# Spreading products moved ahead of V's low parts, a seven-step root for batch 0, and U's ScalarE passes put later

**Trace summary.** How to read it: one execution, slowest core, us unless ns; L and a number is a source line. 1 busy time by engine, 2 the same in 40 slices (tenths; PEclk the granted TensorE clock), 3 DMA queues, 4 the chain that set the end, 5 groups by cost and what they waited for, 6 DMA issues and landing times.

```text
span 205.9 us, 3017 instructions
## 1 busy us (share of the span) xinstructions
PE 179.1 (87%) x1110; PEld 105.9 (51%) x1110; DVE 145.1 (70%) x266; ACT 111.2 (54%) x152; POOL 63.5 (31%) x105
## 2 busy tenths in 40 slices
PE   1930457859899999999999999999999999999994
PEld 1300456756885887444785444444444444444443
DVE  1799998699988988889966868992686831006623
ACT  2298787699797633559669368313216801322200
POOL 4478869463475004140036320007132000000000
PEclk9999995799999999999999999999999999999999
DMA  6999998000039710558940058980005793000752
GB/s 214 373 388 389 387 352 147 0 3 0 5 60 122 155 22 3 102 102 161 223 130 0 0 83 171 229 212 23 3 0 98 148 222 146 0 0 15 139 153 105
DMA packets 54357, 26.19 MB, mean 127 GB/s; under 512 B 47045, under 2 KB 47301, under 8 KB 54341
## 3 DMA queue, kind: packets, MB, share of 16 engines
q1 hardware_dynamic: 54336, 25.98, 49.6%
q10 hardware_dynamic: 6, 0.01, 0.0%
HBM read 11.57 MB, written 4.19 MB: 77 GB/s over the span
## 4 chain that ended last, share of the span: by engine, by line
PE 62%; DVE 21%; DMA 5%; issue 3%; ACT 3%; SPq 2%; POOL 1%; DVEq 0%; POOLq 0%
PE prod L1034 16%; PE prod L1038 16%; PE prod L1036 16%; DMA x<-in_x 5%; PE side L1072 4%; PE prod L1064 3%; DVE xq L779 2%; DVE xn L767 2%; DVE amax L712 2%; DVE bn L793 2%; DVE bn L704 2%; DVE x L788 2%; PE side L1162 1%; ACT xn L469 1%; DVE cq L779 1%
## 5 line engine op out<-in xcount | busy, mean ns | idle before, releaser
L415 POOL TENSOR_TENSOR x<-x,tmask 128x512 f32<-128x512 f32 x16 | 19.9, 1273 | 36.4 <-DVE cq L779 36.4
L1034 PE MATMUL prod<-yT,W_hi 128*128 128x256 f16 (+1 forms) x88 | 27.4, 311 | 0.5 <-DVE x L887 0.5
L1036 PE MATMUL prod<-yT,W_hi 128*128 128x256 f16 (+1 forms) x88 | 27.4, 311 | 0.0
L1038 PE MATMUL prod<-yT,W_lo 128*128 128x256 f16 (+1 forms) x88 | 27.4, 311 | 0.0
L1034 PE MATMUL prod<-UT,zT 128*128 128x512 f16 (+1 forms) x64 | 23.8, 372 | 0.0
L1036 PE MATMUL prod<-UT,zT 128*128 128x512 f16 (+1 forms) x64 | 23.8, 372 | 0.0
L1038 PE MATMUL prod<-UT,zT 128*128 128x512 f16 (+1 forms) x64 | 23.8, 372 | 0.0
L1038 PE MATMUL prod<-VT_hi,yT 128*128 128x512 f16 x56 | 21.2, 379 | 0.0
L1036 PE MATMUL prod<-VT_lo,yT 128*128 128x512 f16 x56 | 21.2, 379 | 0.0
L1034 PE MATMUL prod<-VT_hi,yT 128*128 128x512 f16 x56 | 21.2, 379 | 0.0
L555 ACT ACTIVATE hT<-prod,b,wdown 128x512 f32<-128x512 f32 x8 | 6.2, 778 | 26.2 <-PE prod L1038 26.2
(11 more groups left out here) (157 smaller groups left out, 396.3 us busy)
## 6 DMA issues: line engine op xcount, KB each, us to landing
out<-x SPq DMA_DIRECT2D x15, 256.0 KB, 2.4
x<-in_x SPq DMA_DIRECT2D x6, 512.0 KB, 7.1
cx<-in_ctx SPq DMA_DIRECT2D x3, 1024.0 KB, 14.2
cx<-in_ctx SPq DMA_DIRECT2D x2, 512.0 KB, 8.8
hT<-in_L_ffn_W SPq DMA_DIRECT2D x1, 1024.0 KB, 13.0
x<-in_x SPq DMA_DIRECT2D x1, 1024.0 KB, 14.7
yT<-in_L_ffn_V SPq DMA_DIRECT2D x1, 1024.0 KB, 14.0
zT<-in_L_ffn_U SPq DMA_DIRECT2D x4, 256.0 KB, 8.9
```

The lines of the kernel that those rows point to most:

```text
L415: g.tensor_tensor(xt, xt, tmask[:, b, :], ALU.add).then_inc(mask_added, 1)
L1034: mm(dst, a_hi(c), m_hi(c), start=(c == 0), stop=False)
L1036: mm(dst, a_hi(c), m_lo(c), start=False, stop=False)
L1038: last = mm(dst, a_lo(c), m_hi(c), start=False, stop=(c == 3))
```

**Timings so far.**

| what | before |
|---|---|
| time, median of 3 (lowest, highest) | 206.94 us (206.82, 208.67) |
| profiled execution: its time, its span | 207.71 us, 205.9 us |
| TensorE busy | 179.1 us, 87% |
| VectorE busy | 145.1 us, 70% |
| ScalarE busy | 111.2 us, 54% |
| GpSimd busy | 63.5 us, 31% |
| mean granted TensorE clock | 0.983 |

**Computes.**

```python
x_dq = fp8_quant_dequant(layernorm(x));  w_dq = fp8_quant_dequant(ctx)   # scale = 448 / max|.|
x = x + tanh(g_xattn) * (einsum('bmk,bkn->bmn', x_dq, w_dq) + mask)
y = layernorm(x)
h = relu(einsum('bsd,de->bse', y, W1) + b1)
alpha = softmax(einsum('bse,ek->bsk', h, W2) + b2)
vx = einsum('krd,bsd->bskr', V, y);  uvx = einsum('kdr,bskr->bskd', U, vx)
x = x + tanh(g_ffn) * einsum('bsk,bskd->bsd', alpha, uvx)
```

**Change tried.** Both spreads of the maxima move: that of x ahead of all of `rest_of_V`, that of ctx from behind `rest_of_V(3)` to ahead of it. The keep-warm products ahead of them go from 16 to 30, and those ahead of `turn_y` from 100 to 80. The root of batch 0 (both pairs of tiles) is computed from the same guess by one third-order and one Newton step, seven operations, instead of three Newton steps, nine operations. On ScalarE, `U_hi` moves from ahead of `magic_x1(0)` to behind `hi_pair(0)`, and the four passes of `U_scaled` are split in two pairs between the relus.

```diff
-            def U_scaled():
+            def U_scaled(chunks):
                 act.wait_ge(u_hi_ready, 1)
-                for c in range(C):
+                for c in chunks:
                     nc.scalar.activation(U_raw[:, c, :], U_raw[:, c, :], ACT.Copy, scale=wup[:, 2:3])\
                       .then_inc(u_scaled, 1)
...
-            U_hi()
             magic_x1(0)
             norm_pair(0)
             hi_pair(0)
-            U_scaled()
+            U_hi()
             act.wait_ge(small_loaded, 3 * 16)
             act.wait_ge(w1_lo_ready, 1)
             relu_half(0, 0, 0)
+            U_scaled((0, 1))
             relu_half(0, 0, 1)
             magic_x1(1)
+            U_scaled((2, 3))
             relu_half(0, 0, 2)
...
-                for step in range(3):
-                    link(v.tensor_tensor(newt[:, here], guess[:, here], guess[:, here], ALU.mult))
-                    join()
-                    link(v.scalar_tensor_tensor(newt[:, here], newt[:, here], -0.5, ve[:, B, here], ALU.mult, ALU.mult))
-                    join()
-                    dst = rstd[:, B, here] if step == 2 else guess[:, here]
-                    link(v.scalar_tensor_tensor(dst, newt[:, here], 1.5, guess[:, here], ALU.add, ALU.mult))
-                    join()
+                link(v.tensor_tensor(newt[:, here], guess[:, here], guess[:, here], ALU.mult))
+                join()
+                link(v.tensor_tensor(newt[:, here], newt[:, here], ve[:, B, here], ALU.mult))
+                join()
+                link(v.scalar_tensor_tensor(newt[:, here], newt[:, here], -10.0 / 3.0, newt[:, here], ALU.add, ALU.mult))
+                join()
+                link(v.scalar_tensor_tensor(guess[:, here], newt[:, here], 5.0, guess[:, here], ALU.add, ALU.mult))
+                join()
+                link(v.tensor_tensor(newt[:, here], guess[:, here], guess[:, here], ALU.mult))
+                join()
+                link(v.scalar_tensor_tensor(newt[:, here], newt[:, here], -27.0 / 1024.0, ve[:, B, here],
+                                            ALU.mult, ALU.mult))
+                join()
+                link(v.scalar_tensor_tensor(rstd[:, B, here], newt[:, here], 0.5625, guess[:, here], ALU.add, ALU.mult))
+                join()
...
-            keep_warm(G[3], 16)
-            rest_of_V(0)
+            keep_warm(G[3], 30)
             pe.wait_ge(amax_ready[0], 1)
             spread(G[0][:, 0:P], amax2[:, 0:1]).then_inc(amax_spread[0], 1)
-            for c in range(1, C):
+            for c in range(3):
                 rest_of_V(c)
             pe.wait_ge(amax_ready[1], 1)
             spread(G[1][:, 0:P], amax2[:, 1:2]).then_inc(amax_spread[1], 1)
+            rest_of_V(3)
...
-            keep_warm(G[3], 100)
+            keep_warm(G[3], 80)
             turn_y(0)
```

**Estimate beforehand.** VectorE was taken to set the pace from 32 to 58 us, TensorE 98% busy from 102 us. 206.94 - 2.1 (spreads) - 0.4 (root) = 204.4 us with the clock, 205.6 without; predicted 204.6, range 203.9 to 206.0.

**Outcome.** The edit saved 0.88% of the run time.

| | before | after |
|---|---|---|
| time, median of 10 | 207.53 us (206.82 to 208.69) | 205.75 us (204.91 to 206.84) |
| ratio, 95% interval | | 0.9912 (0.9885 to 0.9939) |
| profiled execution: its time, its span | 207.71 us, 205.9 us | 206.23 us, 204.3 us |
| DVE idle for TensorE's spreads | 2.45 us | 0.42 us |
| mean granted TensorE clock, profiled execution | 0.983 | 1.0 |

A forecast was written before the change was run, and what follows sets the result against it.

The forecast's parts named there:

- main term: Scales of x and ctx, near 32 to 40 us: moving both spreads starts scales(1) at 38.05 instead of 40.13, 2.1 us.
- Faster by over 1%: Whole kernel: chance 0.58 of this outcome, against 0.37 for within 1% and 0.05 for slower.
- the gain reaches the end: Behind the scales VectorE is a dense chain and TensorE 98% busy from 102 us, so front gains should reach the end.
- the full 2.1 us needs the clock: At scales(1): 2.1 us if TensorE's clock holds; about 0.9 us if it falls, rest_of_V(2) then ending near 38.9.
- a gap of 3.2 us: Ahead of rest_of_V: 30 keep-warm products leave about 2.6 us idle; a later 3.2 us gap kept clock 1.00; holding 65%.
- The root: Root of batch 0: seven chained operations instead of nine, 0.4 us per pair; the second pair's mostly runs into ScalarE.
- The passes of U: ScalarE, between the relus: U passes still end near 61.4 us, U_hi behind hi_pair is not waited for; no gain counted.
- The rival, a fall of the clock in the gap ahead of turn_y: About 1.2 us gap after 80 keep-warm products: clock falls, costing 3 us, for 208.6 us; slower had chance 0.05.

**Why the prediction was right in its direction and its main term, and where it missed.**

The forecast was 204.6 us, 2.3 us less than 206.94; measured were 1.8 us less (205.75 against 207.53 us, ratio 0.9912). Faster by over 1% had the largest chance, and the ratio fell just short of that. What is said to come "behind the last maximum of x" is counted from the start of that maximum; all positions are read from one profiled execution of each kernel.

**The main cause is the order of the two spreads.** VectorE used to wait 0.64 us and 1.81 us for spreads that stood behind V's low parts in TensorE's list. With both spreads moved and nothing else, 16 keep-warm products kept, the scale of ctx (scales(1)) followed the last maximum of x after 5.98 us instead of 8.11, as after the whole change (5.99), and the kernel took 205.80 instead of 207.25 us (ratio 0.9944, interval 0.9915 to 0.9974). With the second spread moved alone the trace showed 1.24 us of these 2.13 us, and the time 206.29 instead of 207.53 us (ratio 0.9952); the other 0.89 us needs the first spread moved too. That the gain reaches the end was right too: behind scales(1) VectorE's chain is dense, and TensorE is busy for 99.62 of the last 102 us; of 2.12 us at the scales and 0.39 us at the root, the trace shows 2.5 us at the end.

**Too strict: that the full 2.1 us needs the clock.** The prediction gave 2.1 us if the granted clock held and 0.9 us if it fell, because the third of V's low parts, rest_of_V(2), would then end near 38.9 us. The clock fell in two traces with both spreads moved, with that order alone (0.62 over 32.5 to 37 us) and with the whole change less ScalarE's new order (0.65 over the same stretch), and both had all of the gain: rest_of_V(2) ended at 37.6 and 37.5 us, close to the second maximum at 37.5 and 37.2. These falls lasted from about 33.1 to 36.5 and from 32.2 to 35.6 us, against 31.6 to 38.4 us in the trace of before; the prediction took one trace's fall for a fixed one. A fall as long as that one does matter. With the second spread moved alone the clock was at 0.50 from 30.9 to 37.7 us, and rest_of_V(2) ended 6.72 us behind the start of the last maximum of x, against 5.5 and 5.7 us in those two traces. With both moved and such a fall it would end near 6.6 us (an estimate: its three parts took 6.25 us without the spread between them, and with both spreads moved they start 0.37 us behind that maximum), 1.0 us after the second maximum, and about 1.1 of the 2.1 us would be left. No trace with both spreads moved shows this case; but eight of the ten executions with the order alone had more time at the low clock than the profiled one (mean clock 0.983 against 0.991), and by the medians that kernel gained 1.45 us and not 2.1.

**Wrong: that a gap of 3.2 us which left the clock at 1.00 shows that 2.6 us will.** The prediction gave the holding clock 65%. With 30 keep-warm products the clock fell after a gap of 2.35 us in one execution, held through 2.65, 2.70 and 2.89 us in three others, and in the old order, after 3.88 us, it fell in the middle of the first rest_of_V. With those 30 products alone in the kernel before, the time moved by 0.3% (ratio 0.9968), and none of the ten executions had a mean clock above 0.992. With both spreads moved and 16 products none of ten had a mean clock of 1.0 either; with both moved and 30 products seven of 30 executions had it, over three kernels. The Trainium skill, "TensorE: Matmul & The Clock Gate", section "What's actually happening", says that the number of slow products at a start differs between runs of the same kernel. The runs here agree for falls in mid-kernel: the ten executions of the kernel after had a mean clock of 1.0 in five cases, 0.992 in three and 0.983 in two, and over all traces the first fall began between about 30.9 and 33.7 us or not at all.

**Missed: a second fall behind the change.** Ahead of turn_xq TensorE idles 2.07 us. In two of the four traces with both spreads moved and this gap left as it is the clock was then 0.50 from about 41 to 45 us; forty keep-warm products took 3.7 to 3.9 us instead of 2.40, the attention products behind them came late, and the first add_attn came 9.75 us behind scales(1) instead of 9.18. That is 0.57 us in each of the two, and it is likely a part of the difference between 2.5 us in the undisturbed trace and 1.8 us in the medians. With 30 more keep-warm products in that gap all six executions had a clock of 1.0, the time was 205.23 us and the ratio 0.9894; its interval (0.9872 to 0.9916) overlaps that of the change. It doesn't look like the whole difference: the five executions of the kernel after that had a clock of 1.0 throughout took 205.55 us in the mean, only 0.2 us less than all ten. The rest stays open; the loads, whose own spread moved the maximum of x by 0.86 us between the two profiled executions, are a candidate that no run isolates.

**The root: right.** The prediction gave 0.4 us for the first pair of tiles and little for the second. Seven operations instead of nine took 1.78 us instead of 2.16. With the three Newton steps put back, the sum of the first softmax started 28.62 instead of 28.23 us behind the first add_attn: 0.39 us later in all and not 0.78. So the first pair's share reaches it and the second pair's is absorbed.

**The passes of U: right.** The prediction counted nothing for them. With ScalarE's old order put back the path from the first add_attn to the softmax was the same 28.23 us, and the ratio 0.9936 lies inside the change's own interval. So nothing on that path waited for the earlier relus.

**The rival, a fall of the clock in the gap ahead of turn_y**, did not come: the gap was 0.84 to 1.23 us in the four traces with 80 keep-warm products, and in none did the clock fall there.

**What to carry to other kernels.**

When an engine in a critical chain waits for a tiny product of another, look at what stands ahead of that product in the other engine's list, and move it ahead of what nobody needs soon; with two such waits in a row, price the first also by what it delays of the second. An order that gives the other engine spare time also makes a short fall of its clock harmless. Judge the granted clock by several executions and not by one trace, and ask first whether the products it slows are waited for at all. Where the loads differ from run to run, count positions from the last event ahead of the change.

**What the runs showed of the hardware.**

The granted clock of one and the same stretch differs between executions. In the four profiled executions with 30 keep-warm products and the new order, the clock fell at rest_of_V in one. Ahead of turn_xq TensorE idled 3.19 us both in the kernel before and in that kernel with 30 keep-warm products; the first kept a clock of 1.00 and the second fell to 0.50. A gap of 2.07 us at the same place was followed by a fall in two of four executions. So the length of the last gap alone did not decide it. Keep-warm products that stand ahead of needed ones are themselves slowed by a fall: with the Newton root put back, forty took 3.94 us instead of 2.40, and this is how the fall reached the critical path, 0.57 us later at the first add_attn.
